# Sorted expert rows that carry their share and place, with expert units moved among the attention steps

### What is the reference?

```python
scores = einsum('bhsd,bhnd->bhsn', Q, K) / sqrt(8)        # 16 heads of 8, 64 keys
topk_scores, idx = top_k(scores, 32); w = softmax(topk_scores)
x = x + tanh(g_xattn) * ((w @ V[idx]) @ Wo.T + bo)        # Q from layernorm(x)
xt = layernorm(x)
probs = softmax(xt @ w_router); sel = argmax(probs); wgt = probs[sel]   # 8 experts
y = relu(xt @ w1[sel] + b1[sel]) @ w2[sel] + b2[sel]      # 128 -> 512 -> 128
x = x + tanh(g_ffn) * wgt * y
```

### What does the change do?

Each scattered row is now 258 values wide: the normalised row, the row after attention, its share (with the gate in it) and its place in `out`. A unit therefore forms share times output plus the row itself, and its result is scattered by GpSimd straight into `out`; the store to `ys`, the gather, the final combination and the arithmetic of `units_places` are gone. The buffer is filled with a blank row (share 1, a place beyond the end of `out`, which the scatter drops) in place of zeros. The first chunk's 15 units run beside steps 11 to 15, three in each, and are transposed a group at a time, in the step before; their outputs leave PSUM on VectorE instead of ScalarE. For the second chunk VectorE adds the bias, in place of the two bias matmuls of each unit. The front of the kernel is spread otherwise: tile 1's scores come before step 0, and the later groups of queries in steps 0, 4 and 8. The counts of padding matmuls (`keep_warm`) are changed.

```diff
+RW = 2 * D + 2
+SHARE, PLACE = 2 * D, 2 * D + 1
+TURN = 4
-IDLE_DROP, IDLE_EXP, IDLE_CN, IDLE_CT = (6, 1), 2, (6, 1), 1
-IDLE_STEP = (12, 6, 3, 0)
-IDLE_LOAD = 10
-BESIDE = {10: 2, 11: 2, 12: 2, 13: 2, 14: 2, 15: 2, 16: 2, 17: 1}
+IDLE_DROP, IDLE_EXP, IDLE_CN, IDLE_CT = (8, 3), 2, 6, 1
+IDLE_STEP = 14
+IDLE_LOAD = 16
+BESIDE = {11: 3, 12: 3, 13: 3, 14: 3, 15: 3}
-FRONT_STEP = {0: 3, 1: 4}
+FRONT_STEP = {0: 2, 4: 3, 8: 4}
...
         def _(sp):
-            sp.wait_ge(zeros_set, 1)
-            sp.wait_ge(s_ready, 1)
+            sp.wait_ge(blank_in, 16)
             for ch in range(CHUNKS):
                 sp.dma_start(t["xs"][ch].rearrange("(j p) d -> p j d", p=P),
-                             zeros[:].unsqueeze(1).to_broadcast([P, BLOCKS[ch], D])).then_inc(cleared, 16)
+                             blank[:].unsqueeze(1).to_broadcast([P, BLOCKS[ch], RW])).then_inc(cleared[ch], 16)
...
             def load_rows(u, blk):
+                if u.n >= RING:
+                    left = u.n - RING
+                    sp.wait_ge(stored[left % TURN], 16 * (left // TURN + 1))
                 sp.dma_start(xs_ring[:, u.slot, :], t["xs"][u.chunk][bass.ds(blk * P, P), :]).then_inc(xs_in[u.slot], 16)
-            def store(u, number):
...
-            def put_out(ch):
...
         def _(pool):
             def scatter(k):
...
+                nc.gpsimd.tensor_tensor(rows[:, k, SHARE:SHARE + 1], share[:, k:k + 1], tg[:, 1:2], ALU.mult).then_inc(row_ready, 1)
...
-            def gather(ch):
...
+            def place(u):
+                turn = u.n % TURN
+                pool.wait_ge(y_ready, u.n + 1)
+                pool.nop(nofuse=True)
+                nc.gpsimd.indirect_dma_start(t["out"], bass.IndirectOffsetOnAxis(xs_ring[:, u.slot, PLACE:PLACE + 1].bitcast(U32), 0),
+                                             y_sb[:, turn, :], None, bounds_check=TILES * P - 1, oob_is_err=False).then_inc(stored[turn], 16)
...
         def _(dve):
-            def units_places(ch):
...
-            def combine(ch):
...
+            def unit_bias(u):
...
+            def unit_out(u, y):
+                dve.wait_ge(y_mm, u.n + 1)
+                if u.n >= TURN:
+                    dve.wait_ge(stored[u.n % TURN], 16 * (u.n // TURN))
+                if u.last:
+                    dve.wait_ge(biased_ready, u.j + 1)
+                own = biased[:, u.par, :] if u.last else xs_ring[:, u.slot, D:2 * D]
+                nc.vector.scalar_tensor_tensor(y_sb[:, u.n % TURN, :], y, xs_ring[:, u.slot, SHARE:SHARE + 1], own,
+                                               ALU.mult, ALU.add).then_inc(y_ready, 1)
...
             def step(k):
...
+                beside_out(k, 0)
...
                 if rou and r + 1 in STARTS:
                     dispatch(chunk_of(r))
-                    units_places(chunk_of(r))
+                for i in range(1, TURN):
+                    beside_out(k, i)
...
         def _(pe):
+            def group_rows(k):
+                for i, u in enumerate(beside(k)):
+                    pe.wait_ge(xs_in[u.slot], u.uses * 16)
+                    last = nc.tensor.transpose(ps_p[:, 4 + i, :], xs_ring[:, u.slot, 0:D], ident)
+                last.then_inc(xs_mm, 1)
...
             def probabilities(k, idle):
...
+                if first_beside(k + 1):
+                    pe.wait_ge(y_ready, first_beside(k + 1))
...
             def step(k):
...
+                beside_hidden(k, 0)
...
+                beside_hidden(k, 1)
...
+                beside_out(k, 0)
+                if k + 1 in BESIDE:
+                    group_rows(k + 1)
...
+                beside_hidden(k, 2)
...
+                beside_out(k, 1)
...
                     count_dropped(k)
+                beside_out(k, 2)
+                beside_out(k, 3)
```

More of the change, by code:

```diff
@@ L148, in build @@
         c_t = sb("c_t", [P, P])
-        x1_all = sb("x1_all", [P, TILES, D])
+        rows = sb("rows", [P, TILES, RW])
+        blank = sb("blank", [P, RW])
+        places = sb("places", [P, TILES], I32)
         stats2 = sb("stats2", [P, 6])
@@ L236, in build @@
         xs_mm, xs_ready, h_mm = sem("xs_mm"), sem("xs_ready"), sem("h_mm")
[L237 to L240, removed]
+        h_ready, y_mm, biased_ready = sem("h_ready"), sem("y_mm"), sem("biased_ready")
+        y_ready = sem("y_ready")
+        stored = [sem(f"stored{i}") for i in range(TURN)]
         block = ctx.enter_context(nc.Block())
@@ L253, in __init__, with first_beside, groups @@
                 self.last = self.chunk == CHUNKS - 1
[L255 to L261, removed]
+        def first_beside(k):
+            return sum(BESIDE.get(i, 0) for i in range(k))
         def beside(k):
-            first = sum(BESIDE.get(i, 0) for i in range(k))
-            return [Unit(first + i) for i in range(BESIDE.get(k, 0))]
+            return [Unit(first_beside(k) + i) for i in range(BESIDE.get(k, 0))]
+        def groups(k):
+            return sum(i <= k for i in BESIDE)
         def units_after():
             return [Unit(n) for n in range(UNIT0[-2], UNIT0[-1])]
-        def stores_of(ch):
-            return (UNITS[ch] + 1) // 2
         def has(k, lag):
@@ L337, in _ @@
                     blk = block_of(Unit(n))
-                    if n >= RING:
-                        sp.wait_ge(y_ready, n - RING + 1)
                     load_rows(Unit(n), blk)
                     load_weights(Unit(n), blk)
-                    if n >= RING:
-                        store_upto(n - RING)
-            def put_out(ch):
[L345 to L356, removed]
+            for i in range(TURN):
+                sp.wait_ge(stored[i], 16 * len(range(i, UNIT0[-1], TURN)))
         @block.gpsimd
         def _(pool):
-            nc.gpsimd.memset(zeros[:], 0.0).then_inc(zeros_set, 1)
             nc.gpsimd.memset(half_neg[:], -0.5).then_inc(consts_set, 1)
@@ L419, in scatter @@
+                pool.wait_ge(row_ready, k + 1)
                 pool.nop(nofuse=True)
-                nc.gpsimd.indirect_dma_start(t["xs"][ch], bass.IndirectOffsetOnAxis(slot_now[:, par:par + 1], 0),
-                                             xn2[:, par, :], None).then_inc(scattered[par], 16)
-            def gather(ch):
[L424 to L428, removed]
+                nc.gpsimd.indirect_dma_start(t["xs"][ch], bass.IndirectOffsetOnAxis(slot_now[:, k:k + 1], 0),
+                                             rows[:, k, :], None).then_inc(scattered[par], 16)
@@ L445, in take_out, with step @@
                                         ).then_inc(removed, 1)
-            rsqrt_first(0, 1, 0)
-            spread_keys(0)
-            rsqrt_first(1, ON_DVE, 1)
-            spread_keys(1)
-            rsqrt_first(ON_DVE, TILES, 2)
-            for k in range(TILES + 2):
+            def step(k):
+                left = beside(k - 1)[2:]
                 if has(k, 0):
                     take_out(k, 0)
+                    if len(left) >= 1:
+                        place(left[0])
                     take_out(k, 1)
+                else:
+                    for u in left:
+                        place(u)
+                if has(k, 0):
                     less_max(k)
@@ L458, in _ @@
                     spread_keys(k + 2)
+                if k in NORM_STEP:
+                    rsqrt_first(NORM_STEP[k])
+                u = beside(k)
+                if len(u) >= 1:
+                    place(u[0])
                 if has(k, 2):
                     scatter(k - 2)
+                if len(u) >= 2:
+                    place(u[1])
                 if has(k, 1):
                     rsqrt_second(k - 1)
-            for ch in range(CHUNKS):
-                gather(ch)
+            rsqrt_first(0)
+            spread_keys(0)
+            rsqrt_first(1)
+            spread_keys(1)
+            rsqrt_first(2)
+            pool.wait_ge(places_in, 16)
+            nc.gpsimd.tensor_copy(rows[:, :, PLACE:PLACE + 1].bitcast(I32), places[:].unsqueeze(2)).then_inc(place_set, 1)
+            for k in range(TILES + 2):
+                step(k)
+            for u in beside(TILES + 1)[2:]:
+                place(u)
+            for u in units_after():
+                place(u)
         @block.scalar
@@ L477, in normalise @@
                     act.wait_ge(xt_mm, f - 1)
+                act.wait_ge(r1, [a <= k < b for a, b in NORMS].index(True))
                 nc.scalar.activation(xn[:, f % 2, k - FRONTS[f][0], :], x_all[:, k, :], ACT.Identity,
@@ L494, in front_queries @@
                                      ACT.Identity, bias=bq[:]).then_inc(q_ready, 1)
+            def group_rows(k):
+                u = beside(k)
+                act.wait_ge(xs_mm, groups(k))
+                if first_beside(k - 1):
+                    act.wait_ge(h_mm, first_beside(k - 1))
+                nc.scalar.activation(xs_t[:, k % 2, 0:len(u), :], ps_p[:, 4:4 + len(u), :], ACT.Copy).then_inc(xs_ready, 1)
             def unit_rows(u):
-                act.wait_ge(xs_mm, u.n + 1)
```

(152 more changed lines are left out.)

222 lines of the change are left out of this document (88 added, 134 removed).

### Where does the old version spend its time?

The page is one execution under the profiler, slowest core; times in us unless marked ns, Lnnn a source line. Parts: engine busy times, 40 slices in busy tenths (PEclk is TensorE's granted clock), DMA queues, the critical chain, the costliest instruction groups (busy, mean ns, idle before and its releaser), DMA issues.

```text
span 398.5 us, 6875 instructions
## 1 busy us (share of the span) xinstructions
PE 315.0 (79%) x1828; PEld 224.0 (56%) x1850; DVE 227.3 (57%) x1462; ACT 132.4 (33%) x385; POOL 150.7 (38%) x207
## 2 busy tenths in 40 slices
PE   6868898988978898609898989898897970799930
PEld 2533553654654565307676767676776850699920
DVE  2963879899889998942758584848450013001102
ACT  2262441341332334104242424242313220366610
POOL 4550528646645554612334434343420111007034
PEclk9966999999999999957577858585656555599985
DMA  7799500000000000059715040000000005899513
GB/s 202 199 289 291 161 3 7 3 7 7 2 7 9 7 2 7 9 183 298 235 35 152 20 134 2 8 0 9 1 7 2 7 1 152 254 325 334 183 39 87
DMA packets 37859, 36.68 MB, mean 92 GB/s; under 512 B 4659, under 2 KB 33205, under 8 KB 37813
## 3 DMA queue, kind: packets, MB, share of 16 engines
q1 hardware_dynamic: 35460, 33.76, 28.2%
q0 software_dynamic: 1024, 2.10, 1.7%
q10 hardware_dynamic: 1328, 0.33, 0.4%
HBM read 22.80 MB, written 13.37 MB: 91 GB/s over the span
## 4 chain that ended last, share of the span: by engine, by line
PE 52%; DVE 18%; issue 12%; ACT 6%; DMA 4%; POOL 3%; SPq 2%; DVEq 1%; POOLq 0%; ACTq 0%
PE ps_h L942 9%; PE ps_yx L954 8%; DVE ranks L668 8%; PE ps_p L986 5%; PE ps_att L1032 5%; PE ps_p L882 4%; PE ps_yx L956 3%; DVE drop L813 2%; PE ps_p L987 2%; DMA xs_ring<-xs 2%; PE ps_s L942 2%; ACT h_t L507 2%; PE ps_s L954 2%; PE ps_s L920 2%; PE ps_rou L1020 2%
## 5 line engine op out<-in xcount | busy, mean ns | idle before, releaser
L444 POOL TENSOR_TENSOR rest<-pairs,top_mark 128x512 f32<-128x512 f32 x32 | 37.0, 1158 | 94.6 <-DVE top_mark L676 94.5
L882 PE MATMUL ps_p<-warm_bf 128*128 128x512 bf16 x241 | 65.4, 404 | 0.9 <-issue 0.6
L668 DVE MAX8 ranks<-rest 128x8 f32<-128x32 f32 x512 | 50.5, 177 | 0.0
L668 DVE MAX8 ranks<-pairs 128x8 f32<-128x32 f32 x512 | 50.3, 177 | 0.0
L507 ACT ACTIVATE h_t<-ps_h,w_ring 128x128 f32<-128x128 f32 x92 | 26.3, 368 | 44.1 <-PE ps_h L942 44.1
L954 PE MATMUL ps_yx<-w_ring,h_t 128*128 128x128 f32 x184 | 33.4, 339 | 8.7 <-ACT h_t L507 4.2
L942 PE MATMUL ps_h<-xs_t,w_ring 128*128 128x128 f32 x184 | 36.3, 360 | 3.7 <-ACT xs_t L500 3.7
L752 DVE SCALAR_TENSOR_TENSOR x_all<-x_all,share_all 128x128 f32<-128x128 f32 x16 | 5.6, 352 | 58.1 <-DMA x_all<-ys,back 58.1
L882 PEld LDWEIGHTS ps_p<-warm_bf 128*128 128x128 bf16 x257 | 24.3, 104 | 24.1 <-issue 3.3
L942 PEld LDWEIGHTS ps_h<-xs_t,w_ring 128*128 128x128 f32 x184 | 32.2, 262 | 5.9 <-issue 5.8
L986 PE MATMUL ps_p<-const,z_sb 128*128 128x128 f32 x128 | 31.5, 338 | 4.9 <-DVEq L700 4.7
(11 more groups left out here) (148 smaller groups left out, 532.1 us busy)
## 6 DMA issues: line engine op xcount, KB each, us to landing
w_ring<-in_w SPq DMA_DIRECT2D x30, 578.0 KB, 4.6
xs<-zeros SPq DMA_DIRECT2D x2, 4544.0 KB, 25.7
xs_ring<-xs SPq DMA_DIRECT2D x30, 64.0 KB, 3.7
ys<-y_all SPq DMA_DIRECT2D x14, 128.0 KB, 4.8
out<-x_all SPq DMA_DIRECT2D x8, 128.0 KB, 2.3
x_all<-in_x SPq DMA_DIRECT2D x1, 768.0 KB, 6.9
x_all<-in_x SPq DMA_DIRECT2D x1, 256.0 KB, 4.8
ctx_twice<-in_ctx ACTq DMA_DIRECT2D x1, 256.0 KB, 5.4
```

Source lines behind the costliest of these rows:

```text
L444: nc.gpsimd.tensor_tensor(rest[:, rows, :], pairs[:, par, rows, :], top_mark[:, rows, :], ALU.subtract).then_inc(removed, 1)
L668: last = nc.vector.max(ranks[:, g, 8 * r:8 * r + 8], src[:, g, :])
L882: nc.tensor.matmul(bank, warm_bf[:, 0:P], warm_bf[:], start=True, stop=True)
```

### How fast was the old version?

| what | value |
|---|---|
| median of 3 runs | 401.85 us (400.19 to 404.17) |
| the profiled execution: its time, its span | 400.3 us, 398.5 us |
| PE, DVE, ACT, POOL busy | 79%, 57%, 33%, 38% of the span |
| granted TensorE clock, mean | 0.799 |
| start of `drop` (L813) in steps 0, 1, 6, 7 | 30.09, 49.68, 123.28, 137.32 us |
| start of `drop` (L813) in steps 9 and 15 | 165.12, 293.67 us |
| start of the last tile's `slot_terms` (L706, in step 17) | 328.88 us |
| clearing of `xs` (2 issues) | 4544.0 KB each by the page, DMA busy to about 50 us |

### What did the forecast say?

TensorE was taken to set the time from step 10, with latency chains in steps 16 and 17 and a serial gather at the end. Terms summed to 24 us off 401.85, about 378 us, range 366 to 391.

### Did it help?

Faster: a run takes 11.5% less time than it did.

The kernel after takes 359.6 us (median of 4 runs, 355.86 to 363.8) beside 402.68 us for the kernel before; the ratio is 0.8847 with a 95% interval of 0.8765 to 0.8929. The ratio goes by the two faster runs of the kernel after (355.86 and 356.18 us); those of 363.01 and 363.8 us, at a slightly lower mean clock, are left out of it. The profiled execution took 356.18 us with a span of 354.4 us, against 398.5 us.

A forecast was written before the change was run, and what follows sets the result against it.

The forecast's parts named there:

- The third unit: Steps 11 to 15: a third unit at half clock lengthens each from about 20.5 to 24 us, 17 us lost.
- The front: The steps before the unit steps, step 1 (19.6 us) above all, lose about 3 us of waits.
- case for a slower kernel: TensorE and VectorE alternate, steps 11 to 15 take 30 us each, clearing adds 5 us: near 412 us; slower chance 0.03.
- The end: After the last output, gather, combination and store go: about 4 us instead of 16.8, 13 us gained.
- The second chunk's units: Last 15 units: bias matmuls go, full DMA engines keep pace near 2.4 us, 1 gained; earlier first rows, 2 gained.
- earlier first rows: Second chunk's start: SyncE issues the first rows without a store ahead of them, 2 us gained.
- Step 10: Step 10 no longer opens with the wait for rows landing at 177.9; about 16 us, not 26: 10 gained.
- Steps 16 and 17: These latency chains, 35 us with three units in them, lose some 12 us of unit work: 12 gained.

### Why was the prediction wrong?

The prediction was 378 us, 366 to 391; the kernel takes 359.6. It had the sign of the whole right. Two of its terms came out with the other sign, and two more were mis-sized.

**The third unit (forecast 17 us lost, measured 12.3 us gained): the step that failed.** The prediction priced the unit at the half clock that it read in the rows of before, and took that clock as a property of the work. It changes with where the idle time stands. Before, TensorE idled only 1.7 us in a step of 20 us, in pieces of 0.46, 0.69 and 0.54 us, and ran some 12 us at half clock between two stretches at full clock (230 to 242 us in one case). The main cause of the measured outcome beyond the forecast is that the new order leaves one such gap per step, of 1.77 us, and the mean granted clock of steps 11 to 15 rises from 0.67 to 0.90, so that 574 matmuls keep TensorE busy for 79.1 us where 483 took 88.8. With the kernel before unchanged but for 14 small padding matmuls in those gaps, the five steps fell from 99.7 to 78.0 us and the kernel from 401.1 to 370.8 us (ratio 0.925, 0.918 to 0.932). With only the placing of the units changed a step with three units took 23.9 us at a clock of 0.71, as forecast (24 us), the five steps 111.8 us and the kernel 396.55 us. So in the old order the third unit costs about what was forecast (12.1 us lost over the five steps, 17 forecast), and the diff changed the order. Between that kernel and the kernel after, the five steps differ by 24.4 us: 14.6 are busy time of TensorE, at the higher clock, and 9.8 are idle time, waits that the new order removes. A filler in the one gap left in the kernel after took it to 346.9 us (ratio to before 0.8647 instead of 0.8847). In that kernel's one profile two steps ran wholly at full clock, but in others the clock fell to half with next to no idle time (0.91 over five steps that have 0.5 us of it), so more than the gaps decides the clock, and what else does isn't shown. Which edit of the order closed how much (transposes in groups, outputs read by VectorE, other counts of padding matmuls) is not separated: moving the group's transposes back gave 365.7 us, but the five steps varied by as much (87.4 to 94.8 us) between profiles that share the order of the kernel after.

The page TensorE: Matmul & The Clock Gate of the Trainium skill describes, in its section on a second HAM failure mode, a kernel in which "the PE micro-idles between MM groups frequently enough that HAM oscillates" (HAM is its name for the block that sets TensorE's clock). The trace of the kernel before agrees: gaps of 0.46 to 0.69 us go with a clock that moves between 0.50 and 1.00 in every step.

**The front (forecast 3 us gained, measured 6.7 us lost).** The prediction expected shorter waits from the new spreading, in step 1 above all; the first selection did start 4.2 us earlier, but step 1 took 20.7 us and not 19.6. Its case for a slower kernel had named the doubled clearing of the row buffer (5 us), the sum hadn't. GpSimd's first scatter comes while the DMA engines are full and starts 6.04 us late; TensorE idles for 6.06 us behind it and then runs at half clock to about 87 us, so step 3 takes 23.7 us and not 14.9. With the clearing of the second chunk's buffer issued later, about when tile 1 is routed, the idle time was 2.63 us, step 3 took 16.2 us, and scatters issued beside the clearing afterwards started without delay (0.63 us of idle time). The wait is not for the first clearing itself: with the two clearings in turn it landed at 43 us and the scatter was still 5.59 us late. What the first scatter alone needs from the DMA engines isn't shown. Three packets of the DMA queue named `instruction` (8 KB each) start within the gap, at 63.60, 66.38 and 66.41 us, and the scatter starts 2.5 us after the last; with the second clearing issued later they start at 61.54, 64.13 and 64.16 us, before a scatter at 66.30. Whose code they hold isn't shown either. GPSIMD Engine Reference of the Trainium skill, section on instruction dispatch, tells of a load of about 6 us at the first call of a freshly loaded kernel; no run here shows that the gap is such a load.

**The end (forecast 13 us gained, measured 10.6).** The gather, the combination and the store went as told: from the last output to the end are 6.3 us and not 16.8. The forecast had 4 us for the operation, the issue and the landing; they take 2.3 us more.

**The second chunk's units (forecast 3 us gained in all, measured 6.2).** From the last `slot_terms` to the last output are 46.6 us, not 52.8. The forecast had the full DMA engines hold the pace at 2.4 us a unit; it is 1.89 us, though the rows have doubled in size. So the DMA share of 1.00 from 360 to 370 us of the kernel before was not the bound of its 2.46 us; TensorE was, busy for 10.00 of the 10.00 us there, and the bias matmuls that went (0.48 us a unit) are most of the 0.57 us gained per unit. The 2 us expected from earlier first rows didn't come: the first transpose starts 10.9 us after the last `slot_terms`, against 10.6 us before.

**Step 10 (forecast 10 us gained, measured 10.1).** Units taken out of a step that opened with a wait for their rows gave what was forecast, and placing alone gave as much (28.8 to 18.5 us). The two lengths were each read some 3 us too short (26 and 16 us for 28.8 and 18.7), which cancels.

**Steps 16 and 17 (forecast 12, measured 11.6).** The number is in part luck. The forecast put it all down to the units taken out; with only the placing changed the stretch fell by 7.8 us (35.2 to 27.4), and with the units left in and the gaps filled it fell by 10.5 (to 24.7). The rest of the 11.6 us comes from other parts of the change.

The sum of the misses: 29.3 us too little gain in steps 11 to 15, 9.7 us too much in front, 0.5 us too little in the rest; 24 forecast and 44.1 measured in the profiles.

### What carries over to other kernels?

Where the granted clock is low although an engine looks 90% busy, count the idle pieces and where they stand before pricing work at that clock: filling 1.7 us of gaps per step with padding matmuls gave 7.5% here, more than placing the work anew (1.4%, interval 0.7 to 2.2). A change that reorders TensorE's stream changes the clock, so its price can't be read from durations of the old order alone; bound the sum with the durations at either clock. And when a buffer's filling grows, look at what is issued for the first time while it runs.

### What did the runs show that was not expected?

Padding matmuls made a full engine faster: 14 more in each unit step, five steps together 21.7 us shorter. With a single gap of 1.77 us per step a later stretch of some 3 us runs at half clock in some steps and a longer one in others, so kernels with the same order in these steps had 87.4, 94.3 and 94.8 us. And with the gap filled the clock still fell in three of five steps, at 0.5 us of idle time in all. A scatter by GpSimd beside full DMA engines lands later (9.8 and 7.2 us after its issue, not 2.8 and 4.4) but costs the same 0.63 us of idle time before it, except the first: 5.47 to 6.68 us in four kernels, against 2.63 with the engines empty.
